# Layer 0's inner attention weights through a bf16 scratch in HBM

## The edit

Two HBM scratch tensors in bf16 are added, one each for `wqkv` and `wo` of layer 0. In steps 1 to 12 of the outer attention GpSimd issues 24 copies from HBM to HBM, in phases 2 and 6, each of 64 rows, which read f32 and write bf16. Before the first of the twelve loads GpSimd also waits for all 24 copies. The twelve loads read the scratch for layer 0; for layer 1 they read the f32 weights as before.

```diff
+    d_wi = nc.dram_tensor("wqkv_bf16", [D, 3 * INNER], BF16, kind="Internal").ap()
+    d_wo = nc.dram_tensor("wo_bf16", [INNER, D], BF16, kind="Internal").ap()
...
-    D_out, D_qs = sem("D_out"), sem("D_qs")
+    D_out, D_qs, D_cast = sem("D_out"), sem("D_qs"), sem("D_cast")
...
         def load_inner(l, k):
 
-            w, name, n, sig = (IB[l].wqkv, f"wqkv{l}", 3 * INNER, D_wqkv) if k < 8 else (IB[l].wo, f"wo{l}", D, D_woi)
+            w, src, n, sig = ((IB[l].wqkv, (d_wi, dram["wqkv1"])[l], 3 * INNER, D_wqkv) if k < 8
+                              else (IB[l].wo, (d_wo, dram["wo1"])[l], D, D_woi))
             k -= 8 * (k >= 8)
-            pool.dma_start(w[:, k * n:(k + 1) * n], dram[name][k * 128:(k + 1) * 128, :]).then_inc(sig, 16)
+            pool.dma_start(w[:, k * n:(k + 1) * n], src[k * 128:(k + 1) * 128, :]).then_inc(sig, 16)
+
+        def cast_inner(k):
+
+            dst, src, r = (d_wi, dram["wqkv0"], 64 * k) if k < 16 else (d_wo, dram["wo0"], 64 * (k - 16))
+            pool.dma_start(dst[r:r + 64, :], src[r:r + 64, :]).then_inc(D_cast, 16)
...
+            if p in (2, 6) and 1 <= it <= 12:
+                cast_inner(2 * (it - 1) + p // 4)
             k = 8 * (it - NT + 3) + p - 5
             if k == 0:
                 pool.wait_ge(oP_pj, pj_no["k", 1, NT - 1] + 1)
+                pool.wait_ge(D_cast, 16 * 24)
             if 0 <= k < 12:
                 load_inner(0, k)
```

## The program it belongs to

```python
x = x + layernorm(outer_attention(layernorm(x)))   # 16 heads of 64, window 256
y = layernorm(x)
for l in range(2):                                  # DEPTH
    h = shift_token(y)                              # second half of the features, one token later
    q, k, v = split(h @ wqkv[l])                    # 1024 x 1536
    q, k = rotary_xpos(l2norm(q) * qs[l], l2norm(k) * ks[l])
    y = y + local_attention(q, k, v) @ wo[l]        # 8 heads of 64, window 512; wo 512 x 1024
    h = layernorm(shift_token(y)) * lg[l] + lb[l]
    a, g = split(h @ w1[l] + b1[l])
    y = y + (a * gelu(g)) @ w2[l] + b2[l]
x = x + layernorm(y)
```

## The kernel as it stood

| | |
|---|---|
| device time, median of 3 runs | 2087.56 us (2083.96 to 2088.21) |
| span of the profiled execution, slowest core | 2086.9 us |
| spans of the 8 cores | 2064.8 to 2086.9 us |
| TensorE busy | 85% of the span |
| DMA, software queue | 88.56 MB, 25.9% of 16 engines |
| DMA, hardware queue | 99.91 MB, 30.9% of 16 engines |
| chain that ended last | TensorE 62%, DMA 20%, GpSimd 5% |

### Its profile

One profiled execution on the slowest core, in us unless ns is written; L12 is line 12 of the kernel. 1 busy time (PEld: TensorE's weight loads), 2 busy tenths in 40 slices (PEclk: granted clock), 3 DMA queues, 4 the chain that ended last, 5 costly groups with the idle time before them and its releaser, 6 DMA issues.

```text
span 2086.9 us, 30643 instructions; the slowest of 8 cores (2064.8 to 2086.9 us)
## 1 busy us (share of the span) xinstructions
PE 1781.4 (85%) x10744; PEld 847.0 (41%) x10944; DVE 932.2 (45%) x1689; ACT 857.7 (41%) x1477; POOL 843.6 (40%) x892
## 2 busy tenths in 40 slices
PE   3799999846578778999999999767778899999998
PEld 1355555422234334444444444334434344444443
DVE  1377777625557773222211212657774222223324
ACT  1478888725457663222111101556664121112211
POOL 2667777718967661110000014977771120001100
PEclk9899999968889888999999999988989999999999
DMA  9734454693786876684025441686775774017713
GB/s 174 187 73 92 90 88 89 95 108 82 83 114 99 89 99 102 107 125 59 11 36 71 69 81 30 78 100 108 104 93 104 115 116 69 27 25 152 144 61 101
DMA packets 359155, 190.44 MB, mean 91 GB/s; under 512 B 284204, under 2 KB 333868, under 8 KB 359008
## 3 DMA queue, kind: packets, MB, share of 16 engines
q1 hardware_dynamic: 294656, 99.91, 30.9%
q0 software_dynamic: 64352, 88.56, 25.9%
HBM read 167.40 MB, written 16.78 MB: 88 GB/s over the span
## 4 chain that ended last, share of the span: by engine, by line
PE 62%; DMA 20%; POOL 5%; DVE 4%; ACT 3%; issue 3%; SPq 3%; POOLq 0%; ACTq 0%; DVEq 0%
PE pX L1022 9%; PE pJ L814 9%; PE pJ L1022 6%; DMA h2B<-x_sb 5%; DMA i_pt<-i_p 5%; DMA w1bf<-w1p 4%; DMA o_pt<-o_p 4%; PE pJ L1003 4%; PE pJ L1002 3%; PE pX L1003 3%; PE pS L1003 3%; PE tbf L1003 3%; PE tr L1002 3%; PE pS L1002 3%; PE pX L1002 3%
## 5 line engine op out<-in xcount | busy, mean ns | idle before, releaser
L562 POOL DMA_DIRECT2D w1bf<-w1p x72 | 55.5, 772 | 587.9 <-PE tbf L1003 564.7
L930 PE MATMUL pJ<-i_wqkv,i_xT 128*128 128x512 bf16 x738 | 191.1, 404 | 30.5 <-DVE i_xT L1378 12.1
L1022 PE MATMUL pX<-w2bf,geglu 128*128 128x512 bf16 (+1 forms) x859 | 197.6, 380 | 1.4 <-issue 0.2
L1467 DVE SCALAR_TENSOR_TENSOR geglu<-pX,b1a_sb,gelu 128x512 bf16<-128x512 f32 x88 | 62.0, 746 | 266.1 <-PE pX L1003 266.1
L1210 ACT ACTIVATE gelu<-pJ,b1g_sb 128x512 f32<-128x512 f32 x88 | 55.7, 684 | 291.0 <-PE pJ L1003 291.0
L1210 ACT ACTIVATE gelu<-pS,b1g_sb 128x512 f32<-128x512 f32 (+1 forms) x88 | 55.7, 683 | 241.1 <-PE pS L1003 241.1
L1002 PE MATMUL pJ<-ln2T,w1bf 128*128 128x512 bf16 x336 | 132.3, 394 | 19.0 <-DMA w1bf<-w1p 17.0
L1003 PE MATMUL pJ<-ln2T,w1bf 128*128 128x512 bf16 x352 | 138.5, 393 | 3.6 <-DVE x_sb L1400 2.9
L1003 PE MATMUL pX<-ln2T,w1bf 128*128 128x512 bf16 x352 | 133.4, 379 | 0.7
L1003 PE MATMUL tbf<-ln2T,w1bf 128*128 128x512 bf16 (+1 forms) x352 | 133.4, 379 | 0.6
L1003 PE MATMUL pS<-ln2T,w1bf 128*128 128x512 bf16 (+1 forms) x352 | 133.4, 379 | 0.6
(11 more groups left out here) (176 smaller groups left out, 3840.4 us busy)
## 6 DMA issues: line engine op xcount, KB each, us to landing
w1bf<-w1p POOLq DMA_DIRECT2D x36, 1024.0 KB, 10.4
w2bf<-w POOLq DMA_DIRECT2D x42, 256.0 KB, 11.5
x_scratch<-x_sb POOLq DMA_DIRECT2D x16, 512.0 KB, 4.0
x1b<-x_scratch SPq DMA_DIRECT2D x16, 512.0 KB, 4.8
h2B<-x_sb SPq DMA_DIRECT2D x32, 254.0 KB
out<-x_sb SPq DMA_DIRECT2D x15, 512.0 KB, 2.9
i_wqkv<-wqkv POOLq DMA_DIRECT2D x16, 384.0 KB, 14.2
x_sb<-x POOLq DMA_DIRECT2D x1, 4096.0 KB, 84.1
```

The costliest lines, as they stand in the source:

```text
L562: pool.dma_start(bass.AP(FB[l].w1[n % 2], j * 512, [[4096, 128], [512, nj], [1, gw]]), bass.AP(dram[f"w1p{l}"].tensor, j * 2 * HID * 128 + ...
L930: last = pe.matmul(ps[:], B.xT[e % 2][:, x:x + 128], B.wqkv[:, o:o + INNER], start=(j == 0), stop=(j == 7))
L1022: last = pe.matmul(ps[:, 0:512], B.gg[0:kw, (ii * NHT + kk) * 128:(ii * NHT + kk) * 128 + 128], B.w2[0:kw, kk * D + n * 512:kk * D + n * 5 ...
L1467: dve.scalar_tensor_tensor(out, HB[ht % 2][2 + half][0:ow, :].rearrange("p (t k) -> p t k", t=4), b1a[l][0:ow, ht:ht + 1], B.gl[half][0:ow ...
```

## Measured

New time over old: 0.9972, so close to no change.

| | before | after |
|---|---|---|
| device time, median of 20 runs each | 2087.74 us | 2078.94 us |
| ratio after to before | | 0.9972 (0.9960 to 0.9984) |
| span of the profiled execution, slowest core | 2086.9 us | 2075.8 us |
| spans of the 8 cores in it, mean | 2075.6 us | 2072.2 us |
| first weight load issued, median of the cores | 402.4 us | 411.9 us |

The kernel became faster by 0.28% (0.16 to 0.40), which of 2087.7 us is 5.8 us. The ratio compares undisturbed executions alone: in some others the cores of one die, or of both, ran at a lower clock (0.81 to 0.88 where the rest had 0.94), and the medians hold those too. The last four lines of the table are read from the two traces, the starts by tile on each core, the step from cores 0, 3 and 6.

The account below looks back on a forecast made before the run. TensorE was taken to set the outer attention's pace, full DMA engines to stall it at the loads. From about 2087.6 us, a 17 to 18 us smaller stall, with copies nearly hidden, gave 2069 us, range 2051 to 2082 us.

Parts of the forecast that it names:

- the loads stall the transposes and through them TensorE: At the weight loads, 400 to 455 us: full DMA engines make transposes land in 10.3 us instead of 2.5; TensorE idles.
- The gain at the loads: At the twelve layer 0 weight loads: TensorE's stall shrinks to about 20 us, gaining 17 to 18 us through the end.
- The 37 us of idle time: TensorE's idle time from 400 to 455 us, beside the weight loads, expected to shrink to about 20 us.
- The times of the DMA engines: Estimated engine time: the loads need 15 us instead of 28, at 3.6 us per MB; the copies add about 28 us.
- The step that failed: In twelve outer attention steps: the 24 copies, each issued in about half a microsecond on GpSimd, hide nearly whole.
- The strongest way to slower: Each copy delays a transpose 1.2 us beyond slack, bf16 loads stall as before: about 2115 us; slower had chance 0.07.

## Afterwards

### Why the prediction was wrong

The main cause of the small gain: the 24 copies are not hidden, because their issue sits on GpSimd's round, the operations that it does in order in each step, and that round was already as long as TensorE's step. Two issues of 0.54 and 0.61 us lengthened the outer attention's steps from 23.6 to 24.65 us, and the first weight load came 9.5 us later (411.9 instead of 402.4 us, medians of the cores). With both copies of a step issued where GpSimd waits for ScalarE anyway, the step was 23.66 us and the kernel took 2071.4 us, 0.80% (0.52 to 1.09) under the kernel before in place of 0.28%. With copies of only 8 columns at the old place the step stayed at 24.6 us, so the bytes are not what cost.

Point by point:

- That the loads stall the transposes and through them TensorE, and that loads of bf16 stall them less, was right. Between the first load and the first key projection TensorE idled 18.2 us before and 9.9 us after on the median core, 37.3 and 10.3 on the slowest core of each profile. The transposes beside the loads landed in 4.1 to 10.3 us before, by core, and in 2.9 to 3.3 after. The loads were not tried with the halved read and the conversion apart, so which of the two does it stays open.
- The gain at the loads was put at 17 to 18 us. With the copies out of the way the kernel gained 0.80%, 16.7 us (10.9 to 22.8), so the size held, but partly by luck. The 37 us of idle time were read on the slowest core, taken for the kernel's, and were to halve. On the median core the idle time did halve, but from 18.2 us; on the slowest it fell to under a third. From the first load to the first key projection the slowest core took 62.1 us and the median core 42.9, and after the change 34.1 and 32.5. So the typical core gains some 10 us there, and the slowest one more, since stalls that long were not seen again.
- The times of the DMA engines came out near the estimates. Beside the loads of bf16 the software queue took 27.5% of 70 us for 5.77 MB, 3.3 us per MB, where 3.6 had been put in. The copies raised its share from 60 to 400 us on core 3 from 13.7% to 21.3%, some 26 us where 28 had been put in.
- The step that failed: "I expect the copies to hide nearly whole". It was argued from busy shares, GpSimd's 38.13 of 50 us, and from the store of x, larger than a copy, which leaves TensorE full. The store proved that bytes hide, and they do. It proved nothing of the issue, because the store's own issue was already part of the round. The 12 us that GpSimd idles in 50 are not spare where the copies stand: of the 5.9 us in a step, 2.78 and 1.36 are waits for answers of ScalarE to work that GpSimd itself handed on, and 0.6 is a wait for GpSimd's own last write, and behind an added issue such a wait comes later and lasts as long. Put back alone, with f32 loads, the copies cost 0.59%, 12.3 us (7.1 to 17.5). The two terms, 16.7 less 12.3, are 4.4 us, and 5.8 (3.3 to 8.4) were measured; both terms are wide, so this is agreement and no close test.
- The strongest way to slower named copies that hold up transposes. From 60 to 400 us the transposes land in 2.6 us, against 2.5 before, and the steps are as long with 1 KB copies as with whole ones. The kernel did lose in every one of these steps, but to GpSimd.

What is left of the gain is mostly that of the slowest core, and the metric is its time. Over the executions that the ratios compare and whose cores are listed, the median of all cores was 2072.9 us before (13 executions, on the chip of the experiments) and 2072.4 after (17 executions, a comparison that may cross chips), while the slowest core took 2084.7 and 2077.3 us on average. With both issues in GpSimd's wait, on the chip of the experiments, these were 2065.4 and 2069.6 us. So on a typical core the copies eat nearly all of what the loads give; the change as it stands mainly takes away the long stalls that one core or another had at the loads.

### What to carry to other kernels

An engine's busy share is not its slack: GpSimd was busy 38.13 of 50 us here and had none. Add up its waits in one step and ask whether each is for another engine's own pace or for the answer to work that this engine handed on. Here half a microsecond of added issue ahead of the second kind lengthened the step, and inside that wait it was nearly free (23.66 us for 23.61), so try added issues just before the instruction that waits longest. And compare a stall on all cores before its size goes into a sum, since the page of the slowest core shows the worst case.

### What the runs showed of the hardware

What an issue on GpSimd costs did not depend on the bytes: on core 3 the median issue of a `wqkv` copy took 613 ns with 192 KB and 617 ns with 1 KB of the same 64 rows, though the data landed after 4.1 and 3.0 us. The Trainium skill, Perfetto Trace Analysis, section "DMA Instruction — SWDGE (GPSIMD)", says that the profiled end of such an instruction is the end of descriptor generation and not of the transfer; the trace agrees, with 0.6 us beside 3.0 to 4.1. The Trainium skill, DMA: Bandwidth & Descriptors, section "SWDGE vs HWDGE vs iDMA", says that a DMA which changes the type has to be issued from GpSimd; no run here tried another engine, and by that rule the place in GpSimd's order is what there is to choose.

How long the converting loads stall a core differs widely with the core and the moment: 40.7 to 62.1 us from the first load to the first key projection before the change, 38.6 to 56.6 with copies of 8 columns that no load used, 38.5 to 55.1 with whole copies that no load used, against 30.2 to 37.3 with loads of bf16. What picks the cores that stall longest was not found.
